# A depthwise 3x3 convolution: one tile in six has its first input pass on ScalarE

### What does this kernel compute?

```python
# x: (32, 384, 56, 56) fp32, weight: (384, 1, 3, 3) fp32
def round_to_fixed(x):
    delta = 2.0 ** -16
    return clip(floor(x / delta) * delta, -2.0 ** 15, 2.0 ** 15 - 1)

def round_power_of_2(w):
    shift = clip(round(log2(abs(w) + 1e-45)), -14, 0)
    return sign(w) * exp2(shift)

xq, wq = round_to_fixed(x), round_power_of_2(weight)
out = conv_general_dilated(xq, wq, (1, 1), padding=((1, 1), (1, 1)), feature_group_count=384)
```

### Which lines change?

ScalarE does the shift of tiles 4, 10, 16, ..., 124 (21 of 128 tiles), between its low part of t and its eviction of t - 1, two tiles ahead of their low part. VectorE skips the shift there and waits on a semaphore of its own for those tiles.

```diff
+EVERY, AT = 6, 4
...
+        def act_shifts(t):
+            return t % EVERY == AT
+
+        def on_act_upto(t):
+            return len(range(AT, t + 1, EVERY))
...
+            def shift(t):
+
+                x = xb[:, t % XB, :]
+                act.wait_ge(x_in[t % XB], (t // XB + 1) * 16)
+                nc.scalar.activation(x, x, ACT.Copy, scale=UNIT, bias=-QUARTER).then_inc(act_shifted, 1)
...
                 low_part(t)
+                if t + 2 < TILES and act_shifts(t + 2):
+                    shift(t + 2)
                 if t >= LAG:
                     evict(t - LAG)
...
-                dve.wait_ge(x_shifted, t + 1)
+                if act_shifts(t):
+                    dve.wait_ge(act_shifted, on_act_upto(t))
+                else:
+                    dve.wait_ge(x_shifted, t + 1 - on_act_upto(t))
...
-                if t + 1 < TILES:
+                if t + 1 < TILES and not act_shifts(t + 1):
                     shift(t + 1)
```

More of the change, by code:

```diff
@@ L85, in conv_kernel @@
         x_shifted = sem("x_shifted")
+        act_shifted = sem("act_shifted")
         hi_ready = sem("hi_ready")
```

### What does the profiler show before the change?

The page is one execution under the profiler, slowest core; times in us unless marked ns, Lnnn a source line. Parts: engine busy times, 40 slices in busy tenths (PEclk is TensorE's granted clock), DMA queues, the critical chain, the costliest instruction groups (busy, mean ns, idle before and its releaser), DMA issues.

```text
span 800.1 us, 9165 instructions
## 1 busy us (share of the span) xinstructions
PE 603.5 (75%) x3584; PEld 338.8 (42%) x3584; DVE 778.9 (97%) x548; ACT 676.3 (85%) x641; POOL 0.2 (0%) x4
## 2 busy tenths in 40 slices
PE   3875777777777777777777777777777777777776
PEld 1443444444444444444444444444444444444433
DVE  8899999999999999999999999999999999999992
ACT  3885988888888888888888888888888888888876
POOL 0000000000000000000000000000000000000000
PEclk9998999999999999999999999999999999999999
DMA  9898999999999999999999999999999999999956
GB/s 371 345 380 354 353 398 413 408 423 425 421 422 421 425 421 421 419 422 421 422 421 423 420 419 422 414 418 419 421 413 417 416 419 419 416 417 402 407 211 250
DMA packets 37158, 320.97 MB, mean 401 GB/s; under 512 B 4204, under 2 KB 4348, under 8 KB 4348
## 3 DMA queue, kind: packets, MB, share of 16 engines
q1 hardware_dynamic: 36948, 320.34, 97.5%
q10 hardware_dynamic: 168, 0.06, 0.0%
HBM read 160.34 MB, written 160.04 MB: 400 GB/s over the span
## 4 chain that ended last, share of the span: by engine, by line
DVE 86%; issue 9%; PE 2%; ACT 1%; DMA 1%; ACTq 0%
DVE xb L218 41%; DVE xb L203 22%; DVE hi L211 21%; PE sums L271 2%; DVE lo L225 1%; PE band_ps L254 1%; ACT bands L146 1%; DMA ones<-ones_rows 1%; DVE wd L195 0%; ACT lo L130 0%; ACT ob L139 0%; ACTq L152 0%; DVE wg L181 0%; DVE wa L187 0%; DVE wg L182 0%
## 5 line engine op out<-in xcount | busy, mean ns | idle before, releaser
L271 PE MATMUL sums<-hi,bands 128*128 128x407 f16 x1536 | 392.7, 337 | 176.2 <-DVE hi L211 172.2
L139 ACT ACTIVATE ob<-sums 128x814 f32<-128x814 f32 x384 | 325.4, 851 | 100.6 <-PE sums L271 100.6
L271 PE MATMUL sums<-lo,bands 128*128 128x407 f16 x1536 | 392.8, 337 | 0.0
L218 DVE SCALAR_TENSOR_TENSOR xb<-hi,xb 128x2444 f32<-128x2444 f16 x128 | 344.9, 2695 | 0.0
L130 ACT ACTIVATE lo<-xb 128x2444 f16<-128x2444 f32 x128 | 287.1, 2243 | 5.1 <-DVE xb L218 5.1
L271 PEld LDWEIGHTS sums<-hi,bands 128*128 128x128 f16 x1536 | 141.8, 97 | 301.2 <-DVE hi L211 197.3
L271 PEld LDWEIGHTS sums<-lo,bands 128*128 128x128 f16 x1536 | 150.1, 98 | 118.2 <-issue 1.9
L203 DVE TENSOR_SCALAR xb<-xb 128x2444 f32<-128x2444 f32 x128 | 182.3, 1424 | 0.2 <-DMA xb<-x_rows 0.2
L211 DVE TENSOR_SCALAR hi<-xb 128x2444 f16<-128x2444 f32 x128 | 182.3, 1424 | 0.0
L146 ACT ACTIVATE bands<-band_ps 128x768 f16<-128x768 f32 x128 | 103.3, 807 | 11.3 <-PE band_ps L254 11.3
L225 DVE TENSOR_SCALAR lo<-lo 128x2444 f16<-128x2444 f16 x128 | 101.0, 789 | 6.6 <-ACT lo L130 6.6
(11 more groups left out here) (7 smaller groups left out, 1.9 us busy)
## 6 DMA issues: line engine op xcount, KB each, us to landing
xb<-x_rows SPq DMA_DIRECT2D x128, 1222.0 KB, 14.8
out_rows<-ob SPq DMA_DIRECT2D x128, 1221.0 KB, 12.3
w<-w_rows SPq DMA_DIRECT2D x1, 108.0 KB
ones<-ones_rows ACTq DMA_DIRECT2D x1, 54.0 KB
spread<-spread_rows ACTq DMA_DIRECT2D x1, 2.2 KB
```

What stands on the lines that cost most here:

```text
L139: nc.scalar.activation(ob[:, t % OB, c * OUT_BLOCKS:(c + 1) * OUT_BLOCKS].rearrange("p (h n) -> p h n", h=2), sums[:, (t * CH + c) % PS, : ...
L218: nc.vector.scalar_tensor_tensor(x, hi[:, t % HB, :], -TO_HALF_GRID, x, ALU.add, ALU.subtract).then_inc(rest_ready, 1)
L271: last = nc.tensor.matmul(sums[:, channel % PS, n, 0:HALF], band, parts[k][:, first:first + HALF], start=(side == 0 and k == 0), stop=(sid ...
```

### What were the times without the change?

| what | value |
|---|---|
| median time | 801.82 us (801.78 to 801.92) |
| the profiled execution's own time | 801.87 us |
| its span | 800.1 us |
| granted clock of TensorE, mean | 0.995 |
| VectorE (DVE) busy | 778.9 us, 97% |
| ScalarE (ACT) busy | 676.3 us, 85% |
| TensorE (PE) busy | 603.5 us, 75% |
| DMA moved | 320.97 MB, mean 401 GB/s |
| share of the chain of waits, VectorE | 86% |
| mean of VectorE's passes L203, L218, L211, L225 | 1424, 2695, 1424, 789 ns |

### What happened to the run time?

Run time went up by 1.2%.

| what | value |
|---|---|
| median time after | 811.37 us (810.26 to 812.27, 4 runs) |
| median time before, beside it | 801.81 us (801.78 to 801.92, 4 runs) |
| ratio after / before | 1.0118, 95% interval 1.0101 to 1.0136 |
| span of the profiled execution | 808.5 us |

A forecast was written before the change was run, and what follows sets the result against it. The prediction took VectorE, never idle in the steady stretch, as first bound and a DMA ceiling of 417 to 424 GB/s as second. Gains of about 3, 6 and 2 us gave 801.8 - 11 = 791, set at 790 us, range 779 to 798.

The forecast's parts named there:

- ScalarE's cost: ScalarE gets 21 more passes of 2.24 us; with 0.75 us idle a tile, this was expected to cost little.
- that delay is covered: The 1.5 us delay after a ScalarE pass is hidden: the low part ended 3.1 us before VectorE clipped it.
- forecast sum: Whole kernel: 801.8 - 11 = 791 us, a little less for stretches reaching 422 GB/s, so 790 us.
- the delay that the pass hands on: On ScalarE, a 2.24 us pass delays what follows by about 1.5 us; the next five tiles give it back.
- the DMA as second limit: Loads and stores meet a ceiling of 417 to 424 GB/s; VectorE's possible 5.77 us mean tile would want 434.
- the first term: Stretch before 100 us, below the DMA ceiling at 353 GB/s and a share of 0.94: gain of about 3 us.
- the middle: Larger store backlog: a store may land 20.7 us after issue, against 14.4 us now; gain of about 6 us.
- the end: Last eight tiles, behind the last load's issue: 8 x 0.23, a gain of about 2 us.
- The price of a pass: VectorE saves one 1.42 us pass in each of 21 tiles, 29.9 us; about 772 us if nothing else held.
- The slower case that was named: ScalarE, blocked by a store's buffer, runs the pass late; VectorE and TensorE wait 1.5 us more; about 815 us; slower 0.06.

### Why was the prediction wrong?

It gave 790 us (779 to 798) and the kernel takes 811.37 us: slower by 9.6 us, not faster.

**The main cause of the outcome.** VectorE lost its 1.42 us pass in 21 tiles and got a longer wait in its place: it waits for the shifted tile 34.9 us in 20 waits, mostly 1.69 us a time, and a tile with the shift on ScalarE takes 6.43 us where every tile took 6.00. In the profiled executions VectorE works 26.4 us less and waits 34.9 us more, 8.5 us on balance, and the span grew by 8.4 us. ScalarE comes to the low part only as VectorE begins its last pass (2.69 us) ahead of the shifted tile; low part and shift together end some 4.4 us later. With the shift requested one tile earlier, and nothing else altered, the wait was gone and the kernel took 790.24 us; with the shift put ahead of the low part it took 792.83 us.

**The step that failed: ScalarE's cost, put at next to nothing.** The prediction said that a pass of 2.24 us delays what follows on ScalarE by about 1.5 us, that "that delay is covered" since VectorE clips a low part only 3.1 us after it is made, and "I expect ScalarE to cost little". It checked the work behind the pass, and never when the pass itself can be done and when its result is wanted. Those two times stood in the timeline of before. ScalarE began its low part at 408.99 us and VectorE its next pass at 409.01. With no shift there VectorE would begin its 2.69 us pass at 409.01 and want the shifted tile at about 411.7, while ScalarE would end low part and shift, 2.24 us each, at about 413.5: a wait of some 1.8 us, where 1.69 was measured, against the 1.42 us pass that was saved. The forecast sum had no term for this wait; it came to 34.9 us. ScalarE's idle 0.75 us in a tile says how much work it can take, and not how soon after a request it answers.

**What held: the delay that the pass hands on.** A kernel in which VectorE kept all its shifts and ScalarE only did 20 such passes more, for nobody, took 803.23 us against 801.90, ratio 1.0007 (0.9998 to 1.0016). So ScalarE did have the room, to within 1.3 us, and TensorE's new waits for evictions, 42.9 us there and 37.0 us after the change, are not what cost the time.

**What held: the DMA as second limit.** The prediction read a ceiling of 417 to 424 GB/s, store buffers that hold ScalarE up once a store takes 20.7 us, and a time of 790 us when the pass costs nothing. With the 21 shifts left out on both engines the kernel took 789.88 us at 423 GB/s, with stores landing in 21.8 us and ScalarE waiting 63.3 us for them. From about 200 to 750 us a store landed every 6.04 us, there as in the kernel before, whose tiles took 6.00 us. By the Trainium skill, "DMA: Bandwidth & Descriptors", section "Bandwidth", a core alone was measured at 425 GB/s for 16 MB, loads only, under 435 GB/s for the 16 ports; the profile's 423 agrees, and a load and a store of 1.25 MB each in 6.04 us make 414. After the change itself this limit was not reached: the stores' time to land near the end was 9.2 us, where it had been 14.4.

**The 790 us was in part luck, even where the pass costs nothing.** The forecast gain of 11 us was about 3 before 100 us, 6 from a longer queue and 2 in the last eight tiles. With the shifts left out VectorE was 2.7 us ahead of the kernel before at tile 12 (89 us), 14.9 at tile 66, 13.4 at tile 120 and 13.9 at the last; the profiled executions are 13.2 us apart. So the first term was right, the middle brought some 10.7 us instead of 6, of which about 7 are the stores' longer time to land (21.7 against 14.4 us), and the end 0.5 instead of 2. The source of the rest in the middle stays open. The price of a pass was slightly high too: 21 times 1.42 are 29.9 us, but start to start such a pass takes 1.35 us (415.01 to 416.36 in the timeline before), which makes 28.

**The slower case that was named** had ScalarE blocked by a store's buffer, at about 815 us. The size was near, and half of the mechanism: the pass did come late, but from its place behind the low part. No wait of ScalarE for a store is in the waits after the change.

The Trainium skill, "Perfetto Trace Analysis", section "Optimizing Scalar/DVE Operations", says that with VectorE saturated, moving some work to ScalarE may make sense. The runs agree, 790.24 us against 801.90, provided that the result is asked for early enough: two tiles ahead behind the low part it is 811.37 us.

### What carries over to other kernels?

When work moves to another engine, lay down two times from the timeline before the totals: when that engine, in its own order, can have the result ready, and when the first reader wants it. Spare time on average does not answer that; ordering the work one tile further ahead does, where the input is already there. And before counting the time taken off the busiest engine, look whether transfers take longer and longer to land at a steady rate: here the kernel stopped at 790 us, although VectorE was busy 25.8 us less (753.1 against 778.9).

### What did the runs show of the hardware that was not expected?

The time to land follows the length of the queue, not its rate. With the shifts left out, stores of 1.25 MB took 16.8 us to land at 200 to 300 us and 21.8 us at 600 to 700 us, at the same 423 GB/s. In the changed kernel, which asks for 411 to 422 GB/s, they took 9.2 us near the end.

The interval between landings found the ceiling where the rate did not. The profile gives the kernel before 417 to 422 GB/s from 200 to 700 us, which doesn't tell whether the queue could do more; but a store landed only every 6.04 us while one was issued every 6.00. By their bytes, landings every 6.04 us are 414 GB/s, where the profile shows 423 with the shifts left out. The difference of 2% is not explained.
